# Middle pass with a corner blur: convolution half a slot later, the next mask turned in its place, mask rows first in the queue, statistics later

## The chip, the cores and the metric

One core of one Trainium2 chip runs one program. The metric is the device time of that core in microseconds (us), the median of several executions.

## The reference, cut to what matters

x has shape (8192, 8, 16, 16), float32. Four layers, each added to x after a group normalisation `_gn` (4 groups of 512 values in a row of the batch):

```python
x = x + tt_matvec(_gn(x)) + bias                 # layer 0: a 2048 x 2048 map in tensor-train form
x = x + relu(batchnorm(conv3x3(_gn(x))))         # layer 1
x = x + edge_filter(_gn(x))                      # layer 2
x = x + relu(batchnorm(conv3x3(_gn(x))))         # layer 3

def edge_filter(x):
    mask = clip(x, 0, 1)
    for _ in range(2):
        filtered = blur(mask)                    # 7 x 7 Gaussian, each channel for itself
        local_mean_sq = blur(mask * mask)
        local_var = max(local_mean_sq - filtered * filtered, 0)
        edge_weight = exp(-local_var * 10)
        mask = edge_weight * filtered + (1 - edge_weight) * mask
    return mask > 0.5
```

The two batch normalisations need moments over all 8192 rows, which is why there are three passes.

## The kernel before, in words

**Tiles and passes.** A tile is 128 rows of the batch (a row has 8 x 16 x 16 = 2048 values), 64 tiles in all. `pass_1` computes layer 0 and the convolution of layer 1 (y1) with its moments. `pass_2` applies layer 1's normalisation and relu, does layer 2 and the convolution of layer 3 (y3) with its moments. `pass_3` applies layer 3's normalisation and relu. x and y go through HBM between passes. The change is in `pass_2` (L708 to L1205) alone.

**Slots.** Each engine has its own list of instructions, written by hand in a function `slot(t)` and executed in that order; semaphores are the only tie between engines. `slots` (L76) runs slots -3 to 65 of each list, the middle ones in a loop whose body holds four slots. In slot t the two blur rounds of tile t are computed, and around them work on other tiles: relu of y1 for tile t+3, x2 = x1 + relu on POOL for t+3, moments of x2 for t+2, the normalised rows (xhat) and the turned mask of t+1, the output mask turned back, x3 and its normalisation for t-1, the convolution and y3 of t-2.

**The blur.** The mask of a tile lies turned (pixels on partitions, 128 rows of the batch times 4 channels = 512 columns) in four parts: channel half cg, image half o. `blur_pair(t, it, cg)` (L904) does for round `it` and channel half `cg` first f (blur of the mask), then q (blur of its square): for each image half a whole 128 x 128 matmul (L914, L922), and two 64 x 64 corner matmuls for the rows that cross the halves (L915, L917, L923, L925). f and q have two PSUM banks each, one for each o, so the first matmul on a bank waits until the fsq and difference (f) or the var (q) of the pair before have read it: waits on `fsq_done`, `diff_done`, `var_done` in L912 to L921.

For each unit u = (it, cg, o) this follows: ACT `fsquare` (L987) squares f; DVE `differences` makes step = f - mask (L1117, or mask - f in round two, L1114) and var = q - fsq (L1120); ACT `weigh` (L993) is exp(-10 var); DVE `weighted` (L1127) is step = min(weight, 1) x step; in round one POOL `update` (L873) adds step to the mask, and ACT `square` (L1002) squares the mask for the next q. In round two DVE `threshold` (L1140) compares instead, which gives `over`.

**From mask to x3 to y3.** SP turns `over` with two transposing DMAs (L825) into `over_rows`; DVE adds it to x2 (L1157), which is x3; DVE takes its moments (`norm_stats`, L1103, L1106); POOL's `root` (L858 to L864) turns moments into scale and shift; ACT `normalise_x3` (L1016) and `high_x3` (L1024, the f16 high part), DVE `x3_low` (L1132, the f16 low part); SP turns both with two transposing DMAs (L836); PE `conv` (L942) in four parts n = 0 to 3, each into one of four PSUM banks `ps[n]`; ACT `copy_y3` (L1033) to SBUF; DVE `bn_stats` per channel (L1184); SP stores y3 (L839) and its statistics (L841).

The same four banks `ps` hold the next tile's mask while it is turned: ACT `normalise` (L1008) makes xhat, PE turns it with 16 transposes (L969), DVE clips it into `mask` (L1171, semaphore `mask_in`).

**Order in a slot before.** PE: blur (0,0), conv 0 and 1 of t-2, blur (0,1), 16 transposes for t+1, blur (1,0), conv 2 and 3 of t-2, blur (1,1), where (0,1) is round 0, channel half 1. POOL, which the change leaves alone (L882):

```python
update(t, 0); root(t - 1, 1); update(t, 1)
add_relu(t + 3, 0); root(t + 2, 0); add_relu(t + 3, 1)
```

SP: load of y1 for t+4, mask rows of t-1, load of x1 for t+3, store of x3 of t-1, turned x3 rows of t-1, store of y3 of t-2, store of its statistics. ACT's and DVE's orders are in the functions below and in the diff.

## Time and profile before

| | us |
|---|---|
| median of 3 executions | 7116.0 (7114.98 to 7119.74) |
| the profiled execution, its own time | 7117.05 |
| its span, first to last instruction | 7115.2 |
| PE busy in the span | 5690.6 (80%) |
| DVE busy | 3522.3 (50%) |
| ACT busy | 2783.8 (39%) |
| POOL busy | 2039.5 (29%) |

The span runs from the first to the last instruction; the profiled execution took 1.9 us more than its span. Busy times are sums over all three passes. Pass 1 ends near 3350 us, pass 2 near 6600. A busy PE is not a PE at its peak, since matmuls are pipelined; POOL's spans are rough. The mean granted TensorE clock is 0.899 of full speed. An engine's idle time before an instruction is put down to what released it last ("[idle <- releaser]"); "issue" is idle time with no releaser in the trace.

### The profile page before, as it was taken

Reading aid. Unit: us, or ns where it says so; the run is one execution under the profiler, and the core shown is the slowest. Engines: PE = TensorE matmul, PEld = TensorE weight load, DVE = VectorE, ACT = ScalarE, POOL = GpSimd, SP = SyncE. Lnnn points to the kernel's source line nnn. Section 1 sums busy time; section 2 is a strip of 40 time slices with the busy share of each in tenths; the row PEclk is TensorE's granted clock in tenths of the full one; section 3 lists DMA queues with packets and bytes.
Section 4 is the critical chain, followed back from the end, with each engine's and each line's share of the span. In section 5 each row is a group of like instructions: output and inputs, shape, how many; then the busy total and the mean of one; then the engine's idle time right before and its main releaser. Section 6 shows DMA issues by size and latency. Waiting matters only on the chain. (4 is left out here: it accounts for less than half of the span.)

```text
span 7115.2 us, 81158 instructions
## 1 busy us (share of the span) xinstructions
PE 5690.6 (80%) x26280; PEld 2616.2 (37%) x26280; DVE 3522.3 (50%) x6477; ACT 2783.8 (39%) x4163; POOL 2039.5 (29%) x2127
## 2 busy tenths in 40 slices
PE   7999999999999999994777777777777777776000
PEld 4544545444444444452233332333323232322000
DVE  5333333333333333333666666666666666665333
ACT  2111111111111111112665665656665565654577
POOL 2343343433434334342222222222222222221000
PEclk9999999999999999997888888889988888888555
DMA  2444434444343443443434344443434344443899
GB/s 53 116 105 104 119 93 116 104 105 119 93 116 102 107 117 95 117 101 107 107 100 128 104 125 108 120 119 110 130 105 123 103 125 109 120 104 77 323 426 406
DMA packets 1063852, 918.23 MB, mean 129 GB/s; under 512 B 976904, under 2 KB 981256, under 8 KB 981512
## 3 DMA queue, kind: packets, MB, share of 16 engines
q1 hardware_dynamic: 1063568, 914.48, 45.0%
q8 instruction: 174, 2.85, 0.2%
q14 instruction: 110, 0.90, 0.0%
HBM read 340.74 MB, written 338.69 MB: 95 GB/s over the span
## 5 line engine op out<-in xcount | busy, mean ns | idle before, releaser
L566 PE MATMUL p_tt<-tt_hi,p_xT_hi 128*128 128x512 f16 x4096 | 1553.7, 379 | 23.1 <-DMA p_xT_lo<-p_x_lo 19.3
L566 PE MATMUL p_tt<-tt_lo,p_xT_hi 128*128 128x512 f16 x4096 | 1553.6, 379 | 0.0
L566 PE MATMUL p_tt<-tt_hi,p_xT_lo 128*128 128x512 f16 x4096 | 1553.4, 379 | 0.0
L914 PE MATMUL p_f<-p_mask,p_blur 128*128 128x512 f32 x1024 | 632.1, 713 | 517.8 <-DVE p_step L1114 385.2
L655 DVE SCALAR_TENSOR_TENSOR p_x<-p_tt,p_x 128x512 f32<-128x512 f32 x256 | 177.1, 692 | 1520.5 <-PE p_tt L566 1520.5
L599 ACT ACTIVATE p_x_hi<-p_hat 128x512 f16<-128x512 f32 x256 | 161.1, 629 | 1939.9 <-DVE p_hat L673 1928.8
L873 POOL TENSOR_TENSOR p_mask<-p_mask,p_step 128x512 f32<-128x512 f32 x256 | 335.8, 1312 | 1921.1 <-DVE p_step L1127 1919.3
L566 PEld LDWEIGHTS p_tt<-tt_hi,p_xT_hi 128*128 128x128 f16 x4096 | 400.9, 98 | 505.8 <-DMA p_xT_lo<-p_x_lo 19.6
L566 PEld LDWEIGHTS p_tt<-tt_hi,p_xT_lo 128*128 128x128 f16 x4096 | 401.0, 98 | 484.0 <-issue 1.4
L566 PEld LDWEIGHTS p_tt<-tt_lo,p_xT_hi 128*128 128x128 f16 x4096 | 401.0, 98 | 475.7 <-issue 1.1
L922 PE MATMUL p_q<-p_sq,p_blur 128*128 128x512 f32 x1024 | 572.7, 686 | 0.0
L528 POOL TENSOR_TENSOR p_x_var<-p_x_mv,p_eps 128x1 f32<-128x1 f32 x256 | 106.4, 416 | 1528.3 <-DVE p_x_mv L662 1528.3
L1127 DVE SCALAR_TENSOR_TENSOR p_step<-p_var,p_step 128x512 f32<-128x512 f32 x512 | 339.7, 684 | 345.7 <-ACT p_var L993 345.4
L987 ACT ACTIVATE p_fsq<-p_f 128x512 f32<-128x512 f32 x512 | 295.1, 589 | 490.6 <-PE p_f L917 490.6
L1120 DVE SCALAR_TENSOR_TENSOR p_var<-p_q,p_fsq 128x512 f32<-128x512 f32 x512 | 349.9, 683 | 253.0 <-PE p_q L925 253.0
L914 PEld LDWEIGHTS p_f<-p_mask,p_blur 128*128 128x128 f32 x1024 | 176.7, 211 | 760.6 <-issue 756.9
L942 PE MATMUL p_a<-conv_hi,p_x3T_hi 128*128 128x256 f16 (+2 forms) x704 | 236.6, 340 | 243.4 <-DMA p_x3T_lo<-p_x_lo 243.4
L1251 ACT ACTIVATE p_relu<-p_y,offset,factor 128x256 f32<-128x256 f32 x512 | 370.1, 806 | 144.8 <-DMA p_y<-y_rows 144.8
L610 ACT ACTIVATE p_x_hi<-p_hat 128x512 f16<-128x512 f32 x256 | 147.1, 622 | 700.8 <-DVE p_hat L646 700.8
L993 ACT ACTIVATE p_var<-p_var 128x512 f32<-128x512 f32 x512 | 312.9, 624 | 269.1 <-DVE p_var L1120 269.1
L1027 ACT ACTIVATE p_relu<-p_y,offset,factor 128x256 f32<-128x256 f32 x512 | 387.2, 817 | 59.9 <-DMA p_y<-y_rows 55.1
L585 PE MATMUL p_cv<-conv_hi,p_x1T_hi 128*128 128x256 f16 (+2 forms) x1408 | 375.9, 279 | 19.2 <-ACT p_y L619 12.3
(119 smaller groups left out, 10453.0 us busy)
## 6 DMA issues: line engine op xcount, KB each, us to landing
x_rows<-p_x SPq DMA_DIRECT2D x128, 1024.0 KB, 6.4
y_rows<-p_y SPq DMA_DIRECT2D x128, 1024.0 KB, 4.7
p_y<-y_rows SPq DMA_DIRECT2D x128, 1024.0 KB, 7.7
p_x<-x_rows SPq DMA_DIRECT2D x128, 1024.0 KB, 7.5
p_x<-in_x_dram SPq DMA_DIRECT2D x64, 1024.0 KB, 8.7
out_dram<-p_relu SPq DMA_DIRECT2D x64, 1024.0 KB, 9.1
p_xT_hi<-p_x_hi SPq DMA_TRANSPOSE x256, 2.4
p_xT_lo<-p_x_lo SPq DMA_TRANSPOSE x256, 2.5
```

What stands on the lines that cost most here:

```text
L566: last = nc.tensor.matmul(tt_ps[n % 2][:], a[:, k, :], group(b[:, k, :], n), start=(k == 0 and i == 0), stop=(k == BLOCKS - 1 and i == 2))
L585: last = nc.tensor.matmul(cv_ps[n % 2][:, o:o + P * (j1 - j0)], a[:, w_in, :], b[:, P * j0:P * j1], start=(i == 0 and v == 0), stop=(i == ...
L873: pool.tensor_tensor(m, m, step[:, u, :], ALU.add).then_inc(mask_done, 1)
L914: nc.tensor.matmul(f_ps[o][:], blur[:, o, P * o:P * o + P], m[o], start=True, stop=False, skip_group_check=True)
L922: nc.tensor.matmul(q_ps[o][:], blur[:, o, P * o:P * o + P], s[o], start=True, stop=False, skip_group_check=True)
L942: last = nc.tensor.matmul(ps[n][:, at:at + P * (j1 - j0)], a[:, w_in, :], b[:, P * j0:P * j1], start=(i == 0 and v == 0), stop=(i == len(s ...
L987: act.activation(fsq[:, u % 4, :], f_ps[o][:], ACT.Square).then_inc(fsq_done, 1)
L993: act.activation(var[:, u % 4, :], var[:, u % 4, :], ACT.Exp, scale=-10.0).then_inc(weight_done, 1)
L1027: return act.activation(relu[:, HW * c:HW * c + HW].rearrange("b (h w) -> b h w", w=W), ys[:, t.place(2), :, H * c:H * c + H].rearrange("b ...
L1120: dve.scalar_tensor_tensor(var[:, u % 4, :], q_ps[o][:], 1.0, fsq[:, u % 4, :], ALU.mult, ALU.subtract).then_inc(var_done, 1)
L1127: dve.scalar_tensor_tensor(step[:, u, :], var[:, u % 4, :], 1.0, step[:, u, :], ALU.min, ALU.mult).then_inc(step_done, 1)
L1251: last = act.activation(relu[:, t.place(4), HW * c:HW * c + HW].rearrange("b (h w) -> b h w", w=W), ys[:, t.place(4), :, H * c:H * c + H]. ...
```

## The change

It reorders the lists of PE, ACT, DVE and SP in `pass_2`; POOL's list stays. On PE the 16 transposes of the next mask come behind blur (0,0), and conv 0 and 1 behind blur (0,1). On ACT `normalise` is done for t+2 near the end of the slot instead of for t+1 near its start, `square(t,1,1)` comes ahead of the first fsquare of round two, `normalise_x3` between the fsquares (1,0,0) and (1,0,1), the relus are spread, the copies of y3 stand in other places. On DVE the statistics of y3 are taken a slot later (tile t-3) and near the slot's start, ahead of the four mask copies; the x3 additions come behind `differences(t,0,1,0)`, the moments of x3 behind both `weighted(t,0,1,*)`. On SP the mask rows go first, then the store of y3 of tile t-3, then the load of y1. There is one slot more at the end (to 66). The whole diff:

```diff
--- before.py
+++ after.py
@@ -813,9 +813,6 @@
             def slot(t):
                 f = t + 3
                 g = t + 4
-                if exists(g, tiles):
-                    need(sp, relu_done, t.times(1, 3))
-                    sp.dma_start(ys[:, g.place(2)].rearrange("p w k -> p (w k)"), y1_d[g.times(1)]).then_inc(y_in[g.place(2)], 16)
                 if exists(t - 1, tiles):
                     sp.wait_ge(over_done, t.times(2))
                     sp.sem_inc(turn_clear, 1)
@@ -823,6 +820,16 @@
                     sp.sem_inc(turn_clear, 1)
                     for o in range(2):
                         sp.dma_start_transpose(out=over_rows[:, :, o, :], in_=flat(over[:, o])).then_inc(over_in, 16)
+                if exists(t - 3, tiles):
+                    sp.wait_ge(y3_done, t.times(4, -8))
+                    sp.dma_start(y3_d[t.times(1, -3)], y3[:].rearrange("p w k -> p (w k)")).then_inc(y3_stored, 16)
+                if exists(g, tiles):
+                    need(sp, relu_done, t.times(1, 3))
+                    sp.dma_start(ys[:, g.place(2)].rearrange("p w k -> p (w k)"), y1_d[g.times(1)]).then_inc(y_in[g.place(2)], 16)
+                if exists(t - 3, tiles):
+                    sp.wait_ge(y3_stats, t.times(1, -2))
+                    sp.dma_start(stats_d[t.times(1, -3)], y_st[:].rearrange("p c s -> p (c s)")).then_inc(st_stored, 16)
+                if exists(t - 1, tiles):
                     sp.wait_ge(x3_done, t.times(2))
                 if exists(f, tiles):
                     sp.dma_start(xs[:, f.place(4)], x1_d[f.times(1)]).then_inc(x_in[f.place(4)], 16)
@@ -834,13 +841,8 @@
                     sp.sem_inc(turn_clear, 1)
                     for out, rows in ((x3T_hi, x3_hi), (x3T_lo, x3_lo)):
                         sp.dma_start_transpose(out=out[:], in_=rows[:].rearrange("p w k -> p (w k)")).then_inc(x3T_in, 16)
-                if exists(t - 2, tiles):
-                    sp.wait_ge(y3_done, t.times(4, -4))
-                    sp.dma_start(y3_d[t.times(1, -2)], y3[:].rearrange("p w k -> p (w k)")).then_inc(y3_stored, 16)
-                    sp.wait_ge(y3_stats, t.times(1, -1))
-                    sp.dma_start(stats_d[t.times(1, -2)], y_st[:].rearrange("p c s -> p (c s)")).then_inc(st_stored, 16)
-
-            slots(sp, slot, -3, 3, tiles - 5, tiles + 1)
+
+            slots(sp, slot, -3, 3, tiles - 5, tiles + 2)
             sp.wait_ge(x3_stored, 16 * tiles)
             sp.wait_ge(y3_stored, 16 * tiles)
             sp.wait_ge(st_stored, 16 * tiles)
@@ -927,10 +929,8 @@
 
             def conv(t, n):
 
-                if n >= 2 and exists(t + 3, tiles):
+                if exists(t + 3, tiles):
                     pe.wait_ge(mask_in, t.times(4, n + 13))
-                elif n < 2 and exists(t + 2, tiles):
-                    pe.wait_ge(mask_in, t.times(4, n + 9))
                 elif exists(t - 1, tiles):
                     pe.wait_ge(y3_done, t.times(4, n - 3))
                 if n == 0:
@@ -948,26 +948,22 @@
                 cur, nxt, old = (exists(t + k, tiles) for k in (0, 1, -2))
                 if cur:
                     blur_pair(t, 0, 0)
+                if nxt:
+                    pe.wait_ge(xhat_done, t.times(1, 2))
+                    for j in range(4):
+                        if exists(t - 3, tiles):
+                            pe.wait_ge(y3_done, t.times(4, j - 11))
+                        else:
+                            need(pe, mask_in, t.times(4, j + 1))
+                        for k in range(CG):
+                            c = CG * (j // 2) + k
+                            last = nc.tensor.transpose(ps[j][:, P * k:P * k + P], xhat[:, HW * c + P * (j % 2):HW * c + P * (j % 2) + P], ident)
+                        last.then_inc(tr_mask, 1)
+                if cur:
+                    blur_pair(t, 0, 1)
                 if old:
                     conv(t - 2, 0)
                     conv(t - 2, 1)
-                if cur:
-                    blur_pair(t, 0, 1)
-                if nxt:
-
-                    pe.wait_ge(xhat_done, t.times(1, 2))
-                    for j in range(4):
-                        if old and j < 2:
-                            pe.wait_ge(y3_done, t.times(4, j - 7))
-                        elif exists(t - 3, tiles):
-                            pe.wait_ge(y3_done, t.times(4, j - 11))
-                        else:
-                            need(pe, mask_in, t.times(4, j + 1))
-                        cg, half = j // 2, j % 2
-                        for k in range(CG):
-                            c = CG * cg + k
-                            last = nc.tensor.transpose(ps[j][:, P * k:P * k + P], xhat[:, HW * c + P * half:HW * c + P * half + P], ident)
-                        last.then_inc(tr_mask, 1)
                 if cur:
                     blur_pair(t, 1, 0)
                 if old:
@@ -1038,58 +1034,62 @@
                 f = t + 3
                 if cur:
                     fsquare(t, 0, 0, 0)
+                    weigh(t, 0, 0, 0)
                     fsquare(t, 0, 0, 1)
-                if nxt:
-                    normalise(t + 1)
-                if cur:
-                    weigh(t, 0, 0, 0)
-                if old:
-                    need(act, y3_stored, t.times(16, -32))
-                    need(act, y3_stats, t.times(1, -2))
-                    copy_y3(t - 2, 0)
-                if old:
-                    copy_y3(t - 2, 1)
-                if cur:
-                    weigh(t, 0, 0, 1)
-                    fsquare(t, 0, 1, 0)
                 if far:
                     act.wait_ge(y_in[f.place(2)], loaded(f, 2))
                     need(act, x2_done, f.times(1))
                     relu_y1(f, 0)
                     relu_y1(f, 1)
                 if cur:
+                    weigh(t, 0, 0, 1)
+                if far:
+                    relu_y1(f, 2)
+                    relu_y1(f, 3)
+                if cur:
+                    fsquare(t, 0, 1, 0)
                     square(t, 1, 0)
+                if far:
+                    relu_y1(f, 4)
+                if cur:
+                    weigh(t, 0, 1, 0)
                     fsquare(t, 0, 1, 1)
-                    weigh(t, 0, 1, 0)
                 if far:
-                    for c in range(2, C - 1):
-                        relu_y1(f, c)
+                    relu_y1(f, 5)
                 if cur:
                     weigh(t, 0, 1, 1)
                 if far:
-                    relu_y1(f, C - 1).then_inc(relu_done, 1)
+                    relu_y1(f, 6)
+                    relu_y1(f, 7).then_inc(relu_done, 1)
+                if old:
+                    need(act, y3_stored, t.times(16, -32))
+                    need(act, y3_stats, t.times(1, -2))
+                    copy_y3(t - 2, 0)
+                    copy_y3(t - 2, 1)
+                if cur:
+                    square(t, 1, 1)
+                    fsquare(t, 1, 0, 0)
                 if prv:
                     normalise_x3(t - 1)
                 if cur:
-                    fsquare(t, 1, 0, 0)
+                    fsquare(t, 1, 0, 1)
+                    weigh(t, 1, 0, 0)
+                if prv:
+                    high_x3(t - 1)
+                if cur:
+                    weigh(t, 1, 0, 1)
                 if old:
                     copy_y3(t - 2, 2)
                     copy_y3(t - 2, 3)
-                if cur:
-                    square(t, 1, 1)
-                    fsquare(t, 1, 0, 1)
                 if nxt:
                     square(t + 1, 0, 0)
                 if cur:
                     fsquare(t, 1, 1, 0)
-                    weigh(t, 1, 0, 0)
-                    weigh(t, 1, 0, 1)
-                if prv:
-                    high_x3(t - 1)
+                if exists(t + 2, tiles):
+                    normalise(t + 2)
                 if cur:
                     fsquare(t, 1, 1, 1)
                     weigh(t, 1, 1, 0)
-                if cur:
                     weigh(t, 1, 1, 1)
                 if nxt:
                     square(t + 1, 0, 1)
@@ -1142,12 +1142,25 @@
                 last.then_inc(over_done, 1)
 
             def slot(t):
-                cur, nxt, prv, far, old = (exists(t + k, tiles) for k in (0, 1, -1, 2, -2))
+                cur, nxt, prv, far, old = (exists(t + k, tiles) for k in (0, 1, -1, 2, -3))
                 f = t + 2
                 if cur:
+                    weighted(t, 0, 0, 0)
                     differences(t, 0, 0, 1)
-                    weighted(t, 0, 0, 0)
                     weighted(t, 0, 0, 1)
+                if old:
+                    dve.wait_ge(y3_done, t.times(4, -8))
+                    need(dve, st_stored, t.times(16, -48))
+                    for c in range(C):
+                        last = dve.bn_stats(y_st[:, c, :], y3[:, :, H * c:H * c + H])
+                    last.then_inc(y3_stats, 1)
+                if nxt:
+                    for j in range(4):
+                        dve.wait_ge(tr_mask, t.times(4, j + 5))
+                        dve.tensor_scalar(flat(part(mask, (t + 1).place(2), j // 2, j % 2)), ps[j][:], 0.0, 1.0,
+                                          ALU.max, ALU.min).then_inc(mask_in, 1)
+                if cur:
+                    differences(t, 0, 1, 0)
                 if prv:
                     need(dve, x3_stored, t.times(16, -16))
                     need(dve, x3hat_done, t.times(4, -4))
@@ -1157,52 +1170,34 @@
                         dve.tensor_tensor(x3[:, at], over_rows[:].rearrange("p c o b -> p (c o b)")[:, at],
                                           xs[:, (t - 1).place(4), at], ALU.add).then_inc(x3_done, 1)
                 if cur:
-                    differences(t, 0, 1, 0)
+                    differences(t, 0, 1, 1)
+                    weighted(t, 0, 1, 0)
+                    weighted(t, 0, 1, 1)
                 if prv:
                     dve.wait_ge(x3_done, t.times(2))
                     norm_stats(t - 1, 1, x3[:])
-                if cur:
-                    differences(t, 0, 1, 1)
-                    weighted(t, 0, 1, 0)
-                if nxt:
-                    for j in range(4):
-
-                        dve.wait_ge(tr_mask, t.times(4, j + 5))
-                        dve.tensor_scalar(flat(part(mask, (t + 1).place(2), j // 2, j % 2)), ps[j][:], 0.0, 1.0,
-                                          ALU.max, ALU.min).then_inc(mask_in, 1)
-                if cur:
-                    weighted(t, 0, 1, 1)
                 if far:
                     dve.wait_ge(x2_done, f.times(1, 1))
                     norm_stats(f, 0, xs[:, f.place(4)])
                 if cur:
                     differences(t, 1, 0, 0)
-                if old:
-                    dve.wait_ge(y3_done, t.times(4, -4))
-                    need(dve, st_stored, t.times(16, -32))
-                    for c in range(C):
-                        last = dve.bn_stats(y_st[:, c, :], y3[:, :, H * c:H * c + H])
-                    last.then_inc(y3_stats, 1)
-                if cur:
                     differences(t, 1, 0, 1)
-                if cur:
-                    differences(t, 1, 1, 0)
                     weighted(t, 1, 0, 0)
                     weighted(t, 1, 0, 1)
                     threshold(t, 0)
-                    differences(t, 1, 1, 1)
                 if prv:
                     for j in range(4):
                         x3_low(t - 1, j)
                 if cur:
+                    differences(t, 1, 1, 0)
+                    differences(t, 1, 1, 1)
                     weighted(t, 1, 1, 0)
                     weighted(t, 1, 1, 1)
+                    threshold(t, 1)
                 if nxt:
                     differences(t + 1, 0, 0, 0)
-                if cur:
-                    threshold(t, 1)
-
-            slots(dve, slot, -3, 3, tiles - 5, tiles + 1)
+
+            slots(dve, slot, -3, 3, tiles - 5, tiles + 2)
```

## Rows read from the trace of the kernel before

**Rows 1.** Windows, most of pass 2: from:to, PE, PEld, DVE, ACT, POOL busy, PEclk, DMA, GB/s
```profile
3620.00:6500.00 2880.00, 2219.10 (x8346) 892.26 (x8344) 1892.52 (x3546) 1716.70 (x2506) 726.64 (x790) 0.88 0.42 113
```

**Rows 2.** One line, L1008: count, ns min/median/max, first and last start
```profile
L1008 ACT ACTIVATE p_xhat<-p_x,p_shift,p_rstd x232: 801/807/815, 3582.2 to 6447.6; 128x512 f32<-128x512 f32 x116
```

**Rows 3.** Waits, 4000 to 6000 us (40 slots): total us, times, longest
```profile
PE p_f L914 <- DVE p_step L1114: 243.7, 80, 3.3
...
ACT p_y L1033 <- PE p_a L942: 193.7, 62, 6.4
...
PE p_a L942 <- DMA p_x3T_lo<-p_x_lo: 139.2, 40, 4.2
```

**Rows 4.** Timeline of ACT: start, us, instruction, [idle before <- releaser]
```profile
5004.29 0.63 ACT L993 ACTIVATE p_var<-p_var 128x512 f32<-128x512 f32 x1 [0.39 <-DVE p_var L1120]
...
5009.67 4.75 ACT L1016 ACTIVATE p_x3hat<-p_x,p_shift,p_rstd 128x512 f32<-128x512 f32 x4
...
5014.33 0.57 ACT L987 ACTIVATE p_fsq<-p_f 128x512 f32<-128x512 f32 x1
...
5016.74 0.60 ACT L1033 ACTIVATE p_y<-p_b 128x512 f32<-128x512 f32 x1 [1.20 <-PE p_b L942]
...
5017.24 1.05 ACT L1002 ACTIVATE p_sq<-p_mask 128x1024 f32<-128x1024 f32 x1
...
5026.05 2.18 ACT L1024 ACTIVATE p_x_hi<-p_x3hat 128x512 f16<-128x512 f32 x4
```

**Rows 5.** Timeline of PE, same slot
```profile
5003.25 1.09 PE L969 MATMUL p_a<-ident,p_xhat 128*128 128x128 f32 x8
...
5007.81 1.10 PE L914 MATMUL p_f<-p_mask,p_blur 128*128 128x512 f32 x2 [1.74 <-DVE p_step L1117]
...
5012.25 0.59 PE L925 MATMUL p_q<-p_sq,p_blur 64*64 64x512 f32 x1
...
5016.54 1.02 PE L914 MATMUL p_f<-p_mask,p_blur 128*128 128x512 f32 x2
...
5020.82 2.04 PE L914 MATMUL p_f<-p_mask,p_blur 128*128 128x512 f32 x2 [3.25 <-DVE p_step L1114]
...
5026.81 0.59 PE L923 MATMUL p_q<-p_sq,p_blur 64*64 64x512 f32 x1
```

**Rows 6.** DMA issues, 4000 to 6000 us: count, KB each, median us to landing
```profile
y_rows<-p_y SPq DMA_DIRECT2D x40, 1024.0 KB, 4.9
...
p_over_rows<-p_over SPq DMA_TRANSPOSE x80, 6.7
```

**Rows 7.** Timeline of SP, next slot
```profile
5041.70 5.76 SPq L825 DMA_TRANSPOSE p_over_rows<-p_over  x2
```

**Rows 8.** Timeline of DVE, same slot as Rows 4 and 5
```profile
5000.32 2.74 DVE L1157 TENSOR_TENSOR p_x<-p_over_rows,p_x 128x1024 f32<-128x1024 f16 x2 [0.82 <-DMA p_over_rows<-p_over]
...
5003.58 0.68 DVE L1120 SCALAR_TENSOR_TENSOR p_var<-p_q,p_fsq 128x512 f32<-128x512 f32 x1
...
5004.18 2.46 DVE L1103 BATCH_NORM_STATS2 p_st<-p_x 128x6 f32<-128x512 f32 x4
...
5009.98 1.28 DVE L1171 TENSOR_SCALAR p_mask<-p_b 128x512 f32<-128x512 f32 x2
...
5017.37 2.71 DVE L1184 BATCH_NORM_STATS2 p_y_st<-p_y 128x6 f32<-128x256 f32 x8 [1.16 <-ACT p_y L1033]
...
5020.00 0.67 DVE L1114 SCALAR_TENSOR_TENSOR p_step<-p_f,p_mask 128x512 f32<-128x512 f32 x1
```

**Rows 9.** One line, L1157: count, ns min/median/max, first and last start
```profile
L1157 DVE TENSOR_TENSOR p_x<-p_over_rows,p_x x114: 1210/1222/2297, 3595.4 to 6410.3; 128x1024 f32<-128x1024 f16 x114
```

**Rows 10.** Timeline of POOL, same slot
```profile
5007.17 0.20 POOL L858 TENSOR_TENSOR p_ve<-p_mv,p_eps 128x4 f32<-128x4 f32 x1 [6.33 <-DVE p_mv L1106]
...
5008.94 1.27 POOL L873 TENSOR_TENSOR p_mask<-p_mask,p_step 128x512 f32<-128x512 f32 x1
```

**Rows 11.** Timeline of DVE, at the turn of the loop
```profile
5090.19 0.69 DVE L1117 SCALAR_TENSOR_TENSOR p_step<-p_f,p_mask 128x512 f32<-128x512 f32 x1 [2.86 <-issue]
```

## The prediction

> **What bounds the kernel now.** I read the windows first, then one line that marks the slots, the waits, and last the timeline of one slot. The middle pass fills some 3250 of the 7115 us. In 2880 us of it [rows 1] PE is busy for 2219, DVE for 1893, ACT for 1717, POOL for 727: no engine is full, so the pass is bound by a loop of hand-overs. ACT normalises one tile per slot in four instructions [rows 2]: 232 of them are 58 slots, the last begins at 6447.6, its group 2.1 before, so a slot is (6445.5 - 3582.2)/57 = 50.2 us. The waits [rows 3] name the loop, over 40 slots: PE waits for a second-round difference 243.7 us (6.1 a slot) and for the turned x3 rows before convolution n = 0 another 139.2 (3.5 a slot); ACT waits for that convolution, 193.7 (4.8 a slot), because copy_y3(t-2, 0) stands ahead of weigh(0,0,1) in its queue. So now: turned x3 rows, convolutions 0 and 1, first mask update, second round, statistics of y3 between two differences, x3_low, and again the turned rows.
>
> **The change, part by part.** S is the moment at which PE starts the second whole f matmul (o = 1) of blur_pair(t,0,0), released by diff(t-1,1,1,1). All times below are us after S. On ACT and DVE an instruction behind another starts about 0.1 before its end (5009.67 + 4.75 against 5014.33 [rows 4]), so a run of them counts duration less 0.1, a DVE three-operand step 0.60. A hand-over costs 0.03 to 0.05 between DVE, ACT and POOL, and 0.15 from DVE to PE.
>
> *Convolution later, mask turned earlier (PE).* Nothing is added: 16 transposes take 1.9 (8 take 1.09), a pair of convolutions 3.7 (5012.84 to 5016.54), a blur pair from its second f matmul to the end of q 5.03 (5007.81 to 5012.84) [rows 5]. After S: q ends 5.0, transposes to 7.0, blur (0,1) to 13.1, convolutions 0 and 1 to 16.9 (they wait for DVE's mask copies, the first at 12.9, which costs nothing). x3_low of the slot before ends at -2.3 (below), the two transposing DMAs behind it take SP about 5 (another such pair 5.76 [rows 7]), and with 6.7 us to land [rows 6] the turned rows are there by 10, so the 3.5 us wait of PE goes. Blur (1,0) has its second f released at 19.3 and ends q at 24.4, convolutions 2 and 3 at 28.2. PE is then ahead of the others.
>
> *ACT and DVE, first round.* q of (0,0) ends at 5.03; var 5.1 to 5.8, weigh to 6.4, weighted 6.45, step (0,0,1) 7.05, var 7.65 to 8.35, weigh 8.4 to 9.0, weighted 9.05 to 9.65 [rows 4, 8]. Now DVE has the y3 statistics of tile t-3, 2.71 - 0.1, to 12.25. They wait for nothing (y3 was complete a slot ago), but they are now ahead of the masks. Four mask copies at 0.60: 14.65. Differences (0,1,0), 1.2: 15.85. x3 additions 2.74 - 0.1: 18.5. Step and var (0,1,1) to 19.8, weigh to 20.45, weighted to 21.1.
>
> The timeline shows 2.74 for the two additions [rows 8]; over the pass one takes 1.21 at the least, 1.22 in the median and 2.30 at the most [rows 9]. The Trainium skill (GPSIMD Engine Reference, Specifications) says that POOL shares its SBUF interface with DVE instructions that have two SBUF inputs. By it the additions, which lie beside a mask update now and will not then, take 2 x 1.21 - 0.1 = 2.3 and the slot would be 0.3 shorter, 18 us in all; I keep the row's 2.74 in the sum.
>
> *Statistics of x3 later, with POOL unchanged.* POOL's list stays update(t,0), root(t-1,1), update(t,1). norm_stats(t-1,1) stood before weighted (0,1,0) and now stands behind weighted (0,1,1): so root waits for it, and update(t,1), whose data are ready at 21.1, is queued behind root. From the first bn_stats to root is 2.99 (5004.18 to 5007.17), root takes 1.77 (to 5008.94), two updates 2.5 [rows 8, 10]: 21.1 + 3.0 = 24.1, 25.85, 28.35. That is a new wait of 4.7 us: without it the updates would end at 23.6.
>
> *ACT, second round.* square(1,1) now stands before fsq(1,0,0) and needs those updates: 28.4 to 29.35. fsq 0.5: 29.85. normalise_x3, 4.75 - 0.1, now lies between fsq (1,0,0) and fsq (1,0,1): 34.5. fsq 35.0, weigh 35.5, high_x3 2.1 to 37.6, weigh 38.1, two copies of y3 39.1, square(t+1) 40.05, fsq(1,1,0) 40.55, normalise(t+2) 4 x 0.81 less overlaps = 2.8: 43.35, fsq (1,1,1) ends 43.95 [rows 2, 4]. DVE meanwhile does step (1,0,1) at 35.15, waits for the weigh that ends at 38.25, and then has weighted, two thresholds and four x3_low of 0.60 each to 42.5, step and var (1,1,0) to 43.7, so it is not behind. Step (1,1,1) 44.0 to 44.65, 0.15 to PE: the next S is at **44.8**. What is late next are the two blocks of some 5 us in this loop: the updates behind root, and normalise_x3 ahead of fsq.
>
> *SP.* over_done comes 3.1 after S and the two mask-row transposes go at once, no longer behind the load of y1; SP needs 5.8 for both and the later lands 6.7 after its own issue [rows 6, 7], by 13, and they are wanted at 15.85: nothing gained or lost. The y3 store follows some 6 us later and lands 4.9 after that, by 15 [rows 6]; the copies want it at 22. Load of y1, statistics store, load of x1 and x3 store come later by up to 8 us, each with tens of us before its reader. Cost nil; if the mask rows came 3 us later than that, DVE would wait. The extra slot at the end puts the last y3 stores behind other transfers: y3 of tile 62 goes a slot later and holds the copies of 63; bounded by one landing, -1 to +5, I take 3.
>
> *Turn of the loop.* Every fourth slot DVE stands 2.86 us at the loop's end with nothing to wait for [rows 11]. That gap now falls behind var (0,0,0), in the loop: at most 2.9, at least 0 (if a wait covers it); at S + 5.8 only 0.1 covers it, so 2.8/4 = 0.7 a slot. ACT's own turn stands in no row; it has 1.6 of slack to the var, so between 0 and 1.3/4.
>
> *Clock.* PE will pause between 28.2 and 36 with one matmul pair in it. After its 3.25 us wait in a slot of before, the same two matmuls took 2.04 instead of 1.10, the 1.2 GHz level instead of 2.4, and the last q matmul of that pair was at 0.59 again [rows 5]. Blur (1,1) then runs its f at half speed, which ACT covers (f is wanted at 40.05), and part of q, wanted by DVE at 43.1 (at full speed it ends at 36.0 + 5.0 = 41.0); cost 0 to 2.9, I take 0.4, since full speed was back within that pair.
>
> **Sum.** 44.8 + 0.7 + 0.4 = 45.9 a slot against 50.2, so 4.3 less in each of 61 full slots (the first few are shorter already) = -262, +3 at the end: -259. The profiled execution is 7117.05, 1.05 above the median of 7116.0: 6858, as a median **6857**.
>
> **Rivals.**
> 1. *Everything unseen is covered*: neither the turn nor the clock is paid. 44.8 a slot, 61 x 5.4 = 329 less, 3 more: 6790. For it: PE and SP run ahead; against: the 2.86 gap has no cover where it now falls.
> 2. *The low clock holds through q of blur (1,1)*: from 36.0 on half speed, 5.03 becomes 10.06 and q ends at 46.0 instead of by the 43.1 at which DVE wants it; var (1,1,0) and step (1,1,1) shift by 2.9, on top of the turn's 0.7. 48.4 a slot, 110 less, 3 more: 7009. For it: the pause is longer than any of 3.25; against: the recovery within six us in [rows 5].
> 3. *Slower: it holds on through blur (t+1,0,0).* Then the 5.03 from S to q, where no other work covers PE, doubles as well: 2.9 + 5.0 = 7.9, a slot of 53.4, 3.2 more than now, 195 + 3: 7314. It decides from 4.7 us of clock loss a slot. Against: PE works without a break for 6 us before S, and the pass shows a mean clock of 0.88 now [rows 1]. [...]
> 4. *No change*: the loop is not the one I laid out, and the slot is set by something that the diff leaves alone.
>
> **How the numbers follow.** The forecast (44.8 to 47 a slot) 0.66, rival 1 0.10, rival 2 0.14, rival 3 0.07, rival 4 0.03. The range reaches from rival 1 to rival 2 with a few us: 6785 to 7015. Within 0.2% (14 us, about what a measurement can tell here) is rival 4. Faster 0.90, same 0.03, slower 0.07.
>
> **What would show it.** Slots of 45 to 47 us; PE no longer waits for p_x3T_lo; ACT's copies of p_a wait for nothing; POOL's p_ve waits for p_mv until late and the updates of cg 1 follow root without a gap; ACT's square waits about 5 us for POOL p_mask; DVE's L1114 waits for ACT's fsq behind L1016; one 2.9 us issue gap on DVE in four slots. It is wrong if the updates of cg 1 run ahead of root, if f matmuls after S take 2.0, or if DVE waits for p_over_rows.

## The result, and the profile after

The changed kernel takes **6758.2 us** (median of 4 runs, 6756.5 to 6762.9) against 7116.7 for the kernel before on the same chip: a ratio of 0.950 (0.948 to 0.951). The forecast was 6857, its range 6785 to 7015: right in direction, but it put the time 99 us too high, and the measured time lies 27 us below the range.

In the windows over most of the middle pass, the columns as in [rows 1], PE does almost as many matmuls (8243 against 8346) in 2530 us as before in 2880, and is busy for 2057 us against 2219:

```profile
3620.00:6150.00 2530.00, 2056.72 (x8243) 817.24 (x8241) 1850.13 (x3497) 1681.83 (x2474) 706.00 (x788) 0.90 0.47 127
```

Lines change numbers: L1012 normalises x3 (L1016 before), L916 to L919 are f and L924 to L927 q of the blur, L942 the convolution, L1127 the weighted sum, L1170 the x3 additions, L860 to L866 root, L875 the mask update. The waits of 4000 to 6000 us (some 45 slots), against [rows 3]:

```profile
POOL p_ve L860 <- DVE p_mv L1106: 555.1, 44, 12.6
...
DVE p_step L1114 <- ACT p_fsq L983: 297.9, 112, 3.8
PE p_f L916 <- DVE p_step L1114: 296.1, 157, 4.0
...
ACT p_sq L998 <- POOL p_mask L875: 243.7, 83, 5.4
```

PE's wait for the turned x3 rows and ACT's for the convolution are gone. The new ones are those of the prediction's timetable: POOL stands before root, and ACT's square behind it. One slot on ACT (start, us, instruction, [idle before <- releaser]):

```profile
5058.36 1.06 ACT L1029 ACTIVATE p_y<-p_a 128x512 f32<-128x512 f32 x2
5064.80 1.06 ACT L998 ACTIVATE p_sq<-p_mask 128x1024 f32<-128x1024 f32 x1 [5.38 <-POOL p_mask L875]
5065.76 0.58 ACT L983 ACTIVATE p_fsq<-p_f 128x512 f32<-128x512 f32 x1
5066.24 4.67 ACT L1012 ACTIVATE p_x3hat<-p_x,p_shift,p_rstd 128x512 f32<-128x512 f32 x4
```

The same slot on POOL: moments, root, and at once the two updates that could have run earlier.

```profile
5060.64 0.20 POOL L860 TENSOR_TENSOR p_ve<-p_mv,p_eps 128x4 f32<-128x4 f32 x1 [12.61 <-DVE p_mv L1106]
...
5062.27 2.50 POOL L875 TENSOR_TENSOR p_mask<-p_mask,p_step 128x512 f32<-128x512 f32 x2
```

And on PE, with S = 5036.95; the next S is 5081.33:

```profile
5036.95 1.10 PE L916 MATMUL p_f<-p_mask,p_blur 128*128 128x512 f32 x2 [0.41 <-DVE p_step L1114]
...
5072.26 2.04 PE L916 MATMUL p_f<-p_mask,p_blur 128*128 128x512 f32 x2 [3.20 <-DVE p_step L1114]
5076.14 2.72 PE L924 MATMUL p_q<-p_sq,p_blur 128*128 128x512 f32 x4
...
5081.33 1.10 PE L916 MATMUL p_f<-p_mask,p_blur 128*128 128x512 f32 x2 [0.41 <-DVE p_step L1114]
```

**Where the time went.** From L1012's first start in one slot to that in the next is 44.1 or 44.4 us, and 46.4 in every fourth slot; 57 slots from 3588.6 to 6138.2 give 44.7, against 50.2 before. From the last threshold of tile 0 to that of tile 63 the gain is 344 us; the head of the pass gave 6 more and the end 10, by the profiled executions.

### The profile page after: what moved, and what is told of

Read it like the earlier page. It is cut to its first block and busy times, and to the rows that moved or that the text cites. A ratio compares the mean times of both kernels' runs of the same rounds, so it can differ in the third digit from the quotient of the medians.

```text
span 6755.1 us, 81243 instructions
## 1 busy us (share of the span) xinstructions
PE 5541.2 (82%) x26280; PEld 2546.2 (38%) x26280; DVE 3508.3 (52%) x6477; ACT 2769.2 (41%) x4163; POOL 2015.3 (30%) x2127
## 5 line engine op out<-in xcount | busy, mean ns | idle before, releaser
L916 PE MATMUL p_f<-p_mask,p_blur 128*128 128x512 f32 x1024 | 644.2, 717 | 517.4 <-DVE p_step L1114 421.2
L875 POOL TENSOR_TENSOR p_mask<-p_mask,p_step 128x512 f32<-128x512 f32 x256 | 323.1, 1272 | 1224.0 <-DVE p_step L1127 1224.0
L924 PE MATMUL p_q<-p_sq,p_blur 128*128 128x512 f32 x1024 | 532.2, 643 | 0.3 <-ACT p_sq L998 0.3
L916 PEld LDWEIGHTS p_f<-p_mask,p_blur 128*128 128x128 f32 x1024 | 169.4, 207 | 813.4 <-ACT p_fsq L983 540.4
L1127 DVE SCALAR_TENSOR_TENSOR p_step<-p_var,p_step 128x512 f32<-128x512 f32 x512 | 355.1, 694 | 207.5 <-ACT p_var L989 157.5
L1246 ACT ACTIVATE p_relu<-p_y,offset,factor 128x256 f32<-128x256 f32 x512 | 370.1, 806 | 143.8 <-DMA p_y<-y_rows 143.8
L1023 ACT ACTIVATE p_relu<-p_y,offset,factor 128x256 f32<-128x256 f32 x512 | 401.2, 822 | 60.0 <-DMA p_y<-y_rows 55.1
L998 ACT ACTIVATE p_sq<-p_mask 128x1024 f32<-128x1024 f32 x256 | 269.3, 1052 | 356.7 <-POOL p_mask L875 356.7
L1114 DVE SCALAR_TENSOR_TENSOR p_step<-p_f,p_mask 128x512 f32<-128x512 f32 x256 | 176.4, 689 | 432.8 <-ACT p_fsq L983 432.6
```

The source lines that it names most:

```text
L875: pool.tensor_tensor(m, m, step[:, u, :], ALU.add).then_inc(mask_done, 1)
L916: nc.tensor.matmul(f_ps[o][:], blur[:, o, P * o:P * o + P], m[o], start=True, stop=False, skip_group_check=True)
L924: nc.tensor.matmul(q_ps[o][:], blur[:, o, P * o:P * o + P], s[o], start=True, stop=False, skip_group_check=True)
L998: act.activation(part(sq, it, cg), part(mask, t.place(2), cg), ACT.Square).then_inc(sq_done[it], 1)
L1023: return act.activation(relu[:, HW * c:HW * c + HW].rearrange("b (h w) -> b h w", w=W), ys[:, t.place(2), :, H * c:H * c + H].rearrange("b ...
L1127: dve.scalar_tensor_tensor(step[:, u, :], var[:, u % 4, :], 1.0, step[:, u, :], ALU.min, ALU.mult).then_inc(step_done, 1)
```

## The experiments

Ratios are to the kernel before on the same chip (medians 7108 to 7122). The changed kernel's own is 0.950. Runs named side by side are often of different chips, so a difference of some 14 us between two of them can be the chip's.

| kernel | us | ratio, 95% interval |
|---|---|---|
| e6 mask rows first alone | 6989.3 | 0.982 (0.980, 0.984) |
| e4 convolution move alone | 7506.0 | 1.055 (1.052, 1.058) |
| e8 e4 and mask copies early | 7047.5 | 0.991 (0.990, 0.993) |
| e13 e8 and rows first | 6978.5 | 0.981 (0.979, 0.983) |
| e14 e13 and ScalarE's order | 6940.3 | 0.975 (0.973, 0.977) |
| e15 e13 and VectorE's second half | 7005.5 | 0.984 (0.982, 0.985) |
| e17 e13 and both | 6862.8 | 0.964 (0.962, 0.966) |
| e5 after, convolution first again | 6961.5 | 0.979 (0.978, 0.981) |
| e1 after, update first | 6580.6 | 0.925 (0.922, 0.927) |
| e2 after, y3 statistics behind x3's | 6823.3 | 0.959 (0.956, 0.962) |
| e12 after, extra POOL additions | 6858.4 | 0.964 (0.962, 0.966) |
| e3 after, y1 load first | 6793.8 | 0.955 (0.952, 0.957) |
| e9 e1, y1 load late | 6581.4 | 0.926 (0.924, 0.927) |
| e11 e1, eight slots in the loop | 6569.2 | 0.923 (0.921, 0.925) |
| e10 e1, y3 statistics late, store last | 6584.4 | 0.926 (0.925, 0.928) |
| e16 e10, 28 slots in the loop | 6536.8 | 0.919 (0.917, 0.920) |

### Which part of the change carries the gain

**The convolution alone.** The kernel before with PE's new order, and the copies of y3 behind the relus.

```diff
-                    conv(t - 2, 0)
-                    conv(t - 2, 1)
-                if cur:
-                    blur_pair(t, 0, 1)
...
+                    blur_pair(t, 0, 1)
+                if old:
+                    conv(t - 2, 0)
+                    conv(t - 2, 1)
```

> The kernel before with only the PE order of the change (transposes behind blur (0,0), convolutions 0 and 1 behind blur (0,1)) and the copies of y3 0 and 1 behind the relus on ACT. Theory (the x3 additions stand ahead of difference (0,1,0) on DVE and wait for the mask rows, so a faster PE and ACT only wait there): 0 to 1.5 us a slot less than before, 7020 to 7116. Rival (the wait for the turned x3 rows and ACT's wait for the convolution carry the whole gain): 6780 to 6870.

It costs 390 us; the theory (7020 to 7116) and the rival (6780 to 6870) both missed. The waits of 4000 to 6000 us (35 slots) show why: transposes and convolution share the four PSUM banks, and the moved convolution waits for mask copies that VectorE still does in its old place.

```profile
PE p_a L940 <- DVE p_mask L1166: 412.9, 35, 12.8
```

**Mask copies early.** e4, with the mask copies behind weighted (0,0,1), and the x3 additions and statistics behind differences and weighted sums.

> The kernel before with the convolution move, as in the run of the move alone (7506 us, where the convolution waited 12.2 us for the mask copies), and on VectorE the mask copies behind the weighted sums of (0,0,*), the x3 additions behind differences (0,1,0), and the statistics of x3 behind the weighted sums of (0,1,*). SyncE's order, the y3 statistics, VectorE's second half and GpSimd's order stay as before. Theory (the banks freed by the mask copies are what the moved convolution waits for): the wait goes, and the slot falls from 56 to 46 or 47.5, about 6870 to 6960 us; what is left over 44.2 is the y3 statistics in the middle of the second half (2.6 us). Rival (the mask rows behind the 1 MB load are the larger part): the x3 additions still wait for the turned rows, slot 49 to 51, about 7060 to 7150 us.

That wait is gone and with it 458 us, but a slot is still some 49 us: the theory's 46 to 47.5 was not met, the rival's slot of 49 to 51 was, its 7060 us not quite. As the rival has it, VectorE waits for the mask rows before 48 of the pass's additions, 111 us in all.

**Rows first.** The y1 load behind the mask rows on SP, in the kernel before and in e8.

```diff
-                if exists(g, tiles):
-                    need(sp, relu_done, t.times(1, 3))
-                    sp.dma_start(ys[:, g.place(2)]...
...
                         sp.dma_start_transpose(out=over_rows[:, :, o, :], ...
+                if exists(g, tiles):
+                    need(sp, relu_done, t.times(1, 3))
+                    sp.dma_start(ys[:, g.place(2)]...
```

> The kernel before with one edit: on SyncE's queue the load of y1 behind the two transposing DMAs of the mask rows. Theory: the rows come 3 us sooner (the issue takes 2.6 us instead of 5.8), but in the old order VectorE's x3 additions are followed by work that waits for TensorE and ScalarE anyway; the slot falls by 0 to 1 us, 7050 to 7115 us. Rival: the late rows are what bounds the kernel before: 2.5 us a slot or more, under 6960 us.

> The run with the convolution moved and the mask copies early (7047.5 us, 49 us a slot, x3 additions waiting 2.0 us in 32 slots of 41), with the load of y1 behind the mask rows on SyncE's queue. Theory (the wait for the rows is on the path there): the wait goes and the slot falls by 1 to 2 us, 6925 to 6990 us. Rival (another chain, from blur (1,1) through ScalarE's squares, sets the slot there): under 0.4 us a slot, 7020 to 7050 us.

Alone it gives 131 us, 2.1 a slot, over my 0 to 1 and under the rival's 2.5: both expectations missed. In the kernel before the x3 additions wait for the rows (83 us over the pass), in e6 14, though an addition now takes 1.73 us in the mean instead of 1.40. Why the rest comes as well was not isolated. In e8 the same edit gives 69 us (expected 60 to 120); the wait falls from 111 to 14. But e13 is only 11 us faster than e6: ahead of the rows alone, the convolution move and the early mask copies bring next to nothing yet.

**The second half of the slot.** e14 adds the new ScalarE order to e13 (and puts the y3 statistics behind differences (1,0,1)), e15 VectorE's new second half, e17 both, with the y3 statistics left in the second half.

```diff
 VectorE (e15, e17)
-                    differences(t, 1, 1, 0)
                     weighted(t, 1, 0, 0)
                     weighted(t, 1, 0, 1)
                     threshold(t, 0)
-                    differences(t, 1, 1, 1)
 ... x3_low
+                    differences(t, 1, 1, 0)
+                    differences(t, 1, 1, 1)
                     weighted(t, 1, 1, 0)
                     weighted(t, 1, 1, 1)
+                    threshold(t, 1)
 ...
```

> The run with the convolution moved, the mask copies early and the mask rows first (6978.5 us), with the whole new order of ScalarE (normalise of the x two slots ahead instead of one, the relus spread, copies of y3 2 and 3 behind weigh (1,0,1)), and the statistics of y3 behind differences (1,0,1) instead of behind differences (1,0,0), without which ScalarE and VectorE would wait for each other. Theory (ScalarE waits there for f of a blur 5.3 us in 126 places and the squares come late: the rest of the change's gain, 3.6 us a slot, is ScalarE's order): 6780 to 6870 us. Rival (VectorE's second half carries it, and ScalarE's order alone leaves its sums waiting behind the differences of (1,1,0)): 6930 to 7050 us.

> The run with the convolution moved, the mask copies early and the mask rows first (6978.5 us), with VectorE's new second half (weighted sums and threshold of (1,0,*) and x3_low ahead of differences (1,1,0); the statistics of y3 stay behind differences (1,0,0)); ScalarE as before. Theory (ScalarE's order carries the rest): VectorE then waits for weigh (1,0,*), which ScalarE does only behind fsquare (1,1,0), so TensorE's next blur comes late: 6970 to 7080 us. Rival (VectorE's second half carries it): 6800 to 6900 us.

> The run with the convolution moved, the mask copies early, the rows first and ScalarE's new order (6940.3 us), with VectorE's new second half as well; the statistics of y3 (of the tile of the slot) stay in the second half, behind x3_low. Against the changed kernel (6758.2 us) only the statistics and the stores of y3 stand elsewhere. Theory (the two orders pay only together, since ScalarE alone gave 38 us and VectorE alone cost 27): 6740 to 6830 us. Rival (the gain of the rest is the statistics taken out of the second half): 6880 to 6960 us.

ScalarE alone gives 38 us, VectorE alone costs 27 (as expected), both together give 116: they pay as a pair. e14's theory was wrong (its rival's 6930 to 7050 came), and e17 ended between its two cases. The 105 us left to the changed kernel (1.7 a slot) go with what still differs: the statistics and stores of y3 and, on VectorE, the order of weighted (0,0,0) and differences (0,0,1), which e17's expectation overlooks. The two were not taken apart.

**Convolution first in the new order.**

> The changed kernel with TensorE's old order (convolution 0 and 1 between the two halves of blur (0,0) and (0,1), mask turns behind blur (0,1)) and the copies of y3 0 and 1 behind weigh (0,0,1). VectorE's, GpSimd's and SyncE's orders stay new. Theory: the move of the convolution pays only together with the early mask copies, and here the early mask copies on VectorE wait for turns that TensorE now does behind blur (0,1): VectorE waits 4 to 5 us a slot ahead of the first mask copy, slot 48.5 to 49.5, about 7040 to 7100 us. Rival: the gain of the change sits in VectorE's and SyncE's orders alone, and TensorE's order costs under 0.5 us a slot: 6760 to 6800 us.

Slots of 47.1 to 48.9: the direction of the theory, at 3.3 us a slot (203 us) instead of 4 to 5, so the time lies below its range. VectorE waits 2.5 a slot for turned masks (DVE p_mask L1164 <- PE p_a L969: 105.1 in 42).

### Is the loop the one of the prediction?

**The update ahead of root** on POOL:

```diff
-                if prv:
-                    root(t - 1, 1)
                 if cur:
                     update(t, 1)
+                if prv:
+                    root(t - 1, 1)
```

> The changed kernel with POOL's update(t,1) ahead of root(t-1,1). Theory (the second mask update, held behind root, lies on the loop): the updates end 5.3 us earlier, square(1,1) and fsquare with them, and normalise_x3 then waits for root instead, which ends 1.6 us after the moments, so the gain is 3.9 us a slot: slots near 40.2, 40.7 with the loop's turn, 6510 us. Rival (ACT would be held by something else right behind, the loop is DVE's): below 1 us a slot, 6700 to 6758.

Ordinary slots fall to 41.4, the mean by 2.8 us and the time by 178: the updates behind root were on the path. The forecast gain of 3.9 was not reached. An update now runs beside VectorE's weighted sums, which take 2.58 us for two where they took 1.48, and these 1.1 us are as much as is missing:

```profile
5002.81 2.58 DVE L1127 SCALAR_TENSOR_TENSOR p_step<-p_var,p_step 128x512 f32<-128x512 f32 x2
...
5003.57 1.27 POOL L875 TENSOR_TENSOR p_mask<-p_mask,p_step 128x512 f32<-128x512 f32 x1 [8.99 <-DVE p_step L1127]
```

**POOL busy where it only waited.** Six additions of scratch buffers behind update (t,0):

```diff
+                for k in range(6):
+                    idle(t, k)   # tensor_tensor(idle_out, idle_in, idle_in, add)
```

> The changed kernel with six additions of two 128x512 buffers of their own on GpSimd behind update (t,0) in every slot (1.28 us each alone, some 7.7 us), in a stretch in which GpSimd only waits. They end before the moments of x3, for which GpSimd waits 12.6 us, so GpSimd itself makes nobody late. Beside them VectorE runs the y3 statistics, the mask copies, differences and variance of (0,1,0) and the two x3 additions. Theory (an addition of GpSimd takes the buffer port from VectorE's instructions with two inputs in SBUF, and x3 additions are on the path that sets the slot): the x3 additions go from 2.36 us to 3.5 to 4.7 us for two, instructions with one input or with one in PSUM do not change, the slot grows by what the additions grow, 1.1 to 2.3 us, 61 slots: 6825 to 6900 us. Rival 1 (no sharing): 6750 to 6768 us. Rival 2 (the additions grow but are not on the path): durations up, slot up under 0.3 us, under 6780 us.

All of the theory's signs are there: VectorE's x3 additions (by form, count | busy us, mean ns) go from the first row, of the changed kernel, to the second, of this one, and those with one input in SBUF or with one in PSUM stay as they are (statistics 412 and 409 ns, mask copies 685 and 677).

```profile
L1170 DVE TENSOR_TENSOR p_x<-p_over_rows,p_x 128x1024 f32<-128x1024 f16 x90 | 106.1, 1225 | 0.0
```

```profile
L1179 DVE TENSOR_TENSOR p_x<-p_over_rows,p_x 128x1024 f32<-128x1024 f16 x88 | 165.5, 1919 | 0.0
```

2 x 0.69 = 1.39 a slot, 64 slots, is 89 us; the run is 100 us longer. The additions are on the path, nearly one for one.

**y3 statistics behind those of x3** on VectorE:

> The changed kernel with the y3 statistics of tile t-3 behind the moments of x3 instead of ahead of the mask copies. Theory (DVE's first round is on the loop, and the statistics cost their whole 2.6 us there): 2.6 us a slot less, 6594 us; up to 1 us of it may be lost to a wait for the mask rows, which would be wanted 2.6 us earlier: 6594 to 6660. Rival (the statistics are hidden): 6758.

It was 65 us slower than the changed kernel, outside both cases. In an ordinary slot (43.7 us, 0.4 less) most of the hoped 2.6 is used up: SP issues the x1 load behind its wait for those statistics, so POOL's add_relu waited for x, and then ran beside VectorE's two thresholds, which took 3.45 us instead of 1.29:

```profile
5028.31 2.36 POOL L882 TENSOR_TENSOR p_x<-p_x,p_relu 128x1024 f32<-128x1024 f32 x1 [6.07 <-DMA p_x<-x_rows]
```

```profile
5032.61 3.45 DVE L1140 SCALAR_TENSOR_TENSOR p_over<-p_mask,p_step 128x512 f16<-128x512 f32 x2
...
5032.70 2.80 POOL L882 TENSOR_TENSOR p_x<-p_x,p_relu 128x1024 f32<-128x1024 f32 x1
```

The loss lies in every fourth slot, in which the loop jumps back: 53.2 us against 46.4, 13 times. VectorE's gap at the jump is 5.4 to 5.6 us instead of 2.9, and PE, which has waited for it, then runs at the 1.2 GHz level:

```profile
4771.83 0.69 DVE L1127 SCALAR_TENSOR_TENSOR p_step<-p_var,p_step 128x512 f32<-128x512 f32 x1 [5.44 <-issue]
...
4773.27 2.05 PE L916 MATMUL p_f<-p_mask,p_blur 128*128 128x512 f32 x2 [4.84 <-DVE p_step L1117]
```

**The same with nothing held** (on e1: statistics store last on SP, copies of y3 0 and 1 behind high_x3):

> The run with GpSimd's update ahead of the root (6580.6 us), with the statistics of y3 behind those of x3 on VectorE (as in the run that gave 6823 us), but their store last on SyncE's queue, so that the load of x1 is not held behind them, and ScalarE's copies of y3 0 and 1 behind high_x3, so that they do not wait. Theory (the 2.6 us of the statistics lie on the path from the blur to the x3 additions, and the loss of the earlier run came from the held load and copies alone): slot 39 to 40.5 outside the turns, 6450 to 6540 us. Rival (the statistics are as dear in their new place, since the second round of VectorE is on the path as well): 6570 to 6640 us.

No gain over e1, near the rival's 6570 to 6640: three slots of mostly 40.0 to 41.6, but 45.1 to 45.6 in the slot of the turn. The theory that e2 lost by the held load and copies alone leaves out the turn.

### The turn of the loop

> The changed kernel with the load of y1 again ahead of the turned mask rows on SP. Theory (the mask rows have about 5 us to spare where the x3 additions now stand): no difference, 6750 to 6768, though the two transposing DMAs will take SP about 5.7 us instead of 2.6 beside the load. Rival (mask rows first in the queue carries part of the gain): 1 to 3 us a slot more, 6820 to 6950.

The run is 36 us slower than the changed kernel, between its two cases. Ordinary slots are 44.1 still; the slot of the turn is 48.5 to 49.7 instead of 46.4, which is the 36 us, and the gap on VectorE is 5.53 us instead of 2.87. The first row is of the changed kernel, the second of this run:

```profile
5089.95 0.69 DVE L1127 SCALAR_TENSOR_TENSOR p_step<-p_var,p_step 128x512 f32<-128x512 f32 x1 [2.87 <-issue]
```

```profile
5118.06 0.69 DVE L1127 SCALAR_TENSOR_TENSOR p_step<-p_var,p_step 128x512 f32<-128x512 f32 x1 [5.53 <-issue]
```

> The run with GpSimd's update ahead of the root (6580.6 us), with the load of y1 put behind the store of x3 on SyncE's queue. Theory (the gap of 2.9 us on VectorE at each turn of the loop of four slots is a fetch of code that shares the transfer engines with the load issued 2 to 5 us ahead of it; with the load still earlier it was 5.5 us): with no large load near it the gap falls under 2 us, the slot at the turn costs 0.5 to 1.5 us over the others instead of 2.1, 15 turns, 6555 to 6575 us. Rival (the gap does not depend on transfers): 6575 to 6585 us and a gap of 2.9 us still.

> The run with GpSimd's update ahead of the root (6580.6 us), with the loop of the middle pass holding eight slots instead of four on all five engines (7 turns in place of 14; the instructions of a slot are the same). Theory (VectorE's gap of 2.9 us is paid once for each turn of the loop, with its jump back): the gap stands in every eighth slot, 7 x 2.1 = 15 us less, 6560 to 6572 us. Rival (the gap is paid once for so many instructions fetched, jump or not): the gap stays in every fourth slot, 6576 to 6590 us.

> The run with the update first, the y3 statistics behind those of x3 and their store last (6584.4 us: 40.0 to 41.2 us in three slots and 45.2 to 45.5 at the turn of the loop), with 28 slots in a body of the loop, 2 turns in place of 14. Theory (the turn costs 4.2 us there, once for each jump back, as eight slots gave 11 us for 7 turns less): 12 x 4.2 = 50 us less, 6525 to 6550 us. Rival (part of the gap comes with the instructions fetched, jump or not, and a body this long shows it in other slots): 6560 to 6600 us.

A load put still later changed nothing (e9). That does not test its theory: the load's issue begins 1.0 us after the gap has begun in e1 already. The traces say more. In e3 the load's issue begins 2.6 to 3.1 us before the gap and in e2 the y3 store's 0.8 to 1.0 before, and the gap is 5.1 to 5.9 and 5.4 to 5.6. In e17 it begins 0.9 to 1.1 us before seven of the gaps, which take 4.9 to 5.5, and behind the start of the other six, which take 2.6 to 3.0. In the kernel before, the y3 store's issue begins 0.7 to 1.0 before the gap too, but takes until the gap begins, and the gap stays at 2.8 to 2.9. e15, with the store's issue over 3.3 to 3.6 us before, lies between at 3.6 to 4.1, and one gap of e4 (3.1, issue over 1.6 before) does not fit. So the longer gap mostly goes with a 1 MB transfer whose issue is over before the jump; by what way it does so is not shown.

Fewer turns help: eight slots in a body gave 11 us (expected 15, and no more than chips differ by, but the gap does stand in every eighth slot only), and 28 slots gave 48 over e10 (expected 50). There VectorE waited for issue before a weighted sum once in the pass (whole pass, one line):

```profile
  issue: 2.6, 1
```

The gap goes with the jump back. e16, at 6536.8 us, is the fastest version of this study.

## Why the forecast was 99 us short

The mechanism held, step by step; no rival occurred. The step that failed is a term of the sum, the 44.8 us of the ordinary slot, which measures 44.1, and the range with it: its low end took the turn and the clock as free, but not the 44.8 as uncertain. One more line of the kernel before, the neighbour of the x3 additions of [rows 8]:

```profile
4999.58 1.26 POOL L873 TENSOR_TENSOR p_mask<-p_mask,p_step 128x512 f32<-128x512 f32 x1 [5.69 <-DVE p_step L1127]
```

- **Loop, 44.8 a slot.** In the slot that begins at S = 5036.95 the events agree to 0.1 us until the x3 additions: second weighted sum at 9.03 (9.05 forecast), x3 additions at 15.83 (15.85). They then took 2.36 us, not the 2.74 of [rows 8]: the next step begins at 18.10 (18.5). Root took 1.63, not 1.77, normalise_x3 4.67, not 4.75, and the slot ends at 44.1 where the clock costs nothing. The largest part, 0.38, is the row that was chosen: the median of [rows 9] was 1.22 an addition, and the one in [rows 8] began beside the mask update shown above, as the prediction itself says. The Trainium skill (GPSIMD Engine Reference, Specifications) had the reason, a shared SBUF interface for VectorE instructions with two SBUF inputs, and the trace agrees: POOL was idle beside them, and all 128 additions of the pass took 1.215 to 1.231 us; where e12 filled POOL they took up to 2.06. With this term right the forecast would have been 6839 by the prediction's own 18 us, still outside.
- **Turn, 0.7.** 2.2 in every fourth slot: 0.55. The prediction covered only 0.1 of the gap; its own timetable has VectorE waiting from 5.8 to 6.45 for the weigh there, and the trace shows that wait as 0.70.
- **Clock, 0.4.** f of blur (1,1) ran at 1.2 GHz behind its 3.20 us wait (2.04 us for two) and q partly (2.72 for four, 1.98 at 2.4 GHz), as forecast, but the loop pays 0.26 for it, and only in the turns of the loop in which an ordinary slot takes 44.4: 0.1.
- **SP, nil.** Two mask-row transposes took 2.62 us to issue, not 5.8, once no 1 MB load stood ahead of them. In an ordinary slot of the new order that changes nothing, as forecast, but through the gap at the turn it is worth 36 us (e3), which the prediction did not see; in the old order it is worth 131 us by itself (e6).
- **Number of slots and the ends.** 61 slots were forecast, and a loss of 3 at the end; 63 slots gained, and head and end of the pass gave 16.

Together, on the profiled execution (6858 forecast, 6757 measured): (5.47 - 4.3) x 61 = 71, two slots more at 5.47 = 11, head and end 19: 101 us.

## What to carry to other kernels

In a loop of hand-overs between in-order queues an edit has no price of its own: the convolution move cost 390 us alone, was worth next to nothing once mask copies and rows had moved too (e13 against e6), and in the full new order taking it back costs 203 (e5). The timetable written out instruction by instruction came within 1.5% of the time. Its largest single error, 0.38 of the 1.15 us a slot, came from a duration taken off a slot in which another engine was using the same interface, so take a duration from its distribution, under the neighbours that it will have. Where the timetable shows a ready instruction queued behind one that waits (the updates behind root), that is the next edit: swapping the two gave 178 us more.

## What the runs showed of the hardware

- Beside a GpSimd addition of two SBUF operands, VectorE instructions with two inputs in SBUF took 1.6 to 2.7 times as long (1.225 to 1.92 us for the x3 additions in e12, 1.48 to 2.58 for two weighted sums in e1, 1.29 to 3.45 for two thresholds in e2), while statistics and PSUM copies kept their times. In the lines of e1 and e2 the second of the two ends 0.55 us behind the GpSimd addition, about the time of one of them, so it seems to have stood until that was over. GpSimd's updates kept their 1.27 us, but its longer addition took 2.80 instead of 2.35 beside the thresholds.
- At the jump back of the loop VectorE stands idle for 2.7 to 3.0 us in the changed kernel, once for each of the 13 jumps. With the issue of a 1 MB transfer over before the jump it was 4.9 to 5.9 (e2, e3, seven gaps of e17).
- Two transposing DMAs of the mask rows take SP 2.6 us to issue, and 4.9 to 5.8 behind a 1 MB load (e3 and the kernel before).
